# Four edge passes of a graph network on one core: tiles summed alone and joined afterwards, aggregates stored once, cyclic instruction orders

## The chip, the cores and the metric

The kernel runs on one core of a Trainium2 chip. The metric is the device time of one execution in microseconds, from the first instruction to the last; before the change it is 4206.47 us, the median of three runs (4205.41 to 4206.63). A core has five engines with instruction streams of their own: PE (matrix products; PEld is its loading of weights), DVE (vector work), ACT (activations), POOL (here small vector work and all indirect gathers and scatters) and SP (here only the issue of DMAs). They wait for each other by semaphores.

## The reference

x has 50000 rows of 256 numbers; there are 12500 edges (src, dst), sorted by dst, and a weight for each. All is fp32. Four layers follow each other, each with a residual:

```
h = relu(norm(x));  x = x + h @ W0         # W0: 256x256, zero but for the weights of the few edges with both ends under 256
h = relu(norm(x));  x = x + head(gcn(h))   # gcn: sum over edges of dinv[s] w dinv[d] h[d], plus dinv[s]^2 h[s], times W
h = relu(norm(x));  x = x + leaky(sum over edges of w(s,d) h[d] @ W + b)
h = relu(norm(x));  x = x + layer(layer(h))
   layer(h) = silu(norm((h + mean over edges of h[d]) @ W.T + b) * g + beta)
```

So a node needs four aggregates, sums over its outgoing edges of rows of the nodes at their other ends. Aggregate 2 needs x after layer 2 at those ends, which needs their aggregate 1, and so on. 12500 edges leave at most 12500 nodes with an aggregate; the others share one empty row.

## The kernel before

**Stages.** (1) Setup, to about 383 us: the edges are sorted by src on the chip; a table of node records and the matrices are made. (2) "first", to about 901 us: 14 groups of 3584 rows, x plus the first layer is written to `out`; edge records are scattered to `rec_sorted` in order of src. (3) Four edge passes, edges1 to edges4, from 901 to 2268 us, one for each aggregate. (4) "nodes", to the end: 28 groups of 1792 nodes; each node gathers the 4 KB row of its four aggregates from `table` and runs layers 2 to 4 to `out`.

**An edge pass** goes over 98 tiles of 128 edges in 7 groups of 14 tiles (EG), worked on in 7 pairs (EP); a group's tiles lie in SBUF side by side. It keeps the state of the row at the far end of each edge: edges1 gathers it from `out`, later passes load it from `state`. To it comes the aggregate that the node at the far end had in the previous pass: a gather by index R_LAST from `column[k]`, a compact copy of that aggregate. Index 12544 (NONE) is the empty row.
- edges1: gather x; copy to resid, stored as state; norm; the message is relu(norm) times R_C1.
- edges2: norm of the state again, relu plus gathered, turn, hidden product, relu, head product, add to the state (resid, stored); norm; message, turned by PE through W_sum, times R_C2. Aggregates get bias and leaky in `pre`.
- edges3: state plus gathered, stored; norm; relu times R_C3.
- edges4: norm of the state again, relu plus gathered, turn, W_av0, norm of the product, turn, silu, W_av1, times R_C3.

**The sum over edges with the same src** (add_within, add_carried, L1409 to L1421). PE spreads the tile's sources into rows (spread_sources), DVE compares (compare_sources, L1938): `same[a,b]` is 1 where edges a and b share a source, so `same @ message` gives each edge the sum over its tile. A source can run on from the tile before; `goes_on` picks those edges and the last row of the preceding tile's sums is added by a second product into the same accumulator. Tile g's sums thus need tile g-1's, copied out of the accumulator by ACT (copy_sums, L1067):

```
pe.matmul(sum_bank[g % 2][:, 0:D], same[:, g, :], message(g), start=True, stop=False)
pe.matmul(sum_bank[g % 2][:, 0:D], goes_on[:, g, :], sums[:, (g - 1) % EG, :], start=False, stop=True)
```

The last edge of a source so holds its whole aggregate. store_table (L598) writes every group's sums twice: to `column[k]`, for the next pass, and to columns k of `table`, for the node stage.

**What sets the order.** Each engine runs a list written by hand: a group has 7 or 14 slots (steps), in a slot it does its share of one pair, and POOL issues the next group's gathers in the last 7 (edges_pass, L840). SP loads a group's records (load_rec), its state, and stores. PE's accumulators are rings: two banks for turns, three for products, two for sums. A power (L818 to L822) on POOL is eps addition and then the power.

## Time and profile before

| | before |
|---|---|
| median of 3 runs | 4206.47 us |
| the profiled execution | 4206.85 us, span 4205.1 us |
| busy: PE, DVE, POOL, ACT | 3651.8, 3249.7, 2733.6, 2262.1 us (87, 77, 65, 54% of the span) |
| instructions: PE, DVE, ACT, POOL | 19345, 9593, 5640, 4487 |
| DMA | 638.85 MB, 152 GB/s in the mean |
| edges1: 901 to 1146 us | PE 142, DVE 184, ACT 36, POOL 155 us busy; DMA share 0.67; granted PE clock 0.78 |
| edges2: 1146 to 1617 us | PE 421, DVE 364, ACT 135, POOL 250; 0.47; 0.95 |
| edges3: 1617 to 1888 us | PE 146, DVE 197, ACT 36, POOL 162; 0.87; 0.75 |
| edges4: 1888 to 2268 us | PE 336, DVE 278, ACT 116, POOL 210; 0.40; 0.95 |
| nodes: 2268 to 4205 us | PE 1822, DVE 1530, ACT 1373, POOL 1411; 0.47; 0.97 |

A row of a timeline reads: start, duration, engine, line, operation, out<-in, shapes, count, and in brackets how long the engine had been idle and who released it. Each fp32 product of 256 columns stands there as two instructions, a transpose as one. A row of the windows gives the length of a stretch, each engine's busy time (and its instructions), the granted clock, the share of the 16 DMA engines' time and GB/s. A row of the groups of instructions gives the count, busy time in all and mean ns of one, then the idle time before them.

### The profile page before, as it was taken

What the parts mean: (1) busy time and instruction counts of PE and PEld (TensorE: products, weight loads), DVE (VectorE), ACT (ScalarE), POOL (GpSimd) and SP (SyncE); (2) the same over time, 40 slices, a digit from 0 to 9 for tenths busy, and PEclk for the clock granted to TensorE, in tenths of its full rate; (3) what the DMA queues carried; (4) which work ended last, traced back from release to release, by engine and by line L of the source; (5) the groups of instructions that cost most, each with busy time, mean ns of one, the idle gap of its engine ahead of it and who ended that gap; (6) DMA issues with size and microseconds to landing.
All of it is one profiled execution on the core that took longest, in us unless ns stands there. A gap on an engine that the chain in (4) does not pass through costs nothing.

```text
span 4205.1 us, 76474 instructions
## 1 busy us (share of the span) xinstructions
PE 3651.8 (87%) x19345; PEld 2940.3 (70%) x19345; DVE 3249.7 (77%) x9593; ACT 2262.1 (54%) x5640; POOL 2733.6 (65%) x4487
## 2 busy tenths in 40 slices
PE   7995999966589994567997999999999999999998
PEld 6774777744378883445886877777878777777876
DVE  8998777758778884877884878787878778887877
ACT  6773666631123331112333777777767777777776
POOL 3443888867566643656663777777767777777775
PEclk9997999987889997778998999999999999999999
DMA  1001666646735536994443444445454444444443
GB/s 38 0 0 55 211 207 210 211 137 227 253 88 153 175 123 163 246 278 103 109 105 114 158 161 161 164 157 167 157 176 153 165 168 157 166 161 162 161 165 112
DMA packets 297107, 638.85 MB, mean 152 GB/s; under 512 B 86686, under 2 KB 176725, under 8 KB 280662
## 3 DMA queue, kind: packets, MB, share of 16 engines
q1 hardware_dynamic: 212374, 380.00, 26.7%
q0 software_dynamic: 84672, 258.17, 21.0%
q8 instruction: 22, 0.36, 0.0%
q14 instruction: 39, 0.32, 0.0%
HBM read 404.34 MB, written 233.72 MB: 152 GB/s over the span
## 4 chain that ended last, share of the span: by engine, by line
PE 25%; issue 21%; POOL 18%; DVE 15%; DMA 15%; ACT 4%; DVEq 1%; POOLq 1%; SPq 0%; ACTq 0%
DMA got<-table,node_now 12%; PE bank L1490 5%; PE bank L1377 4%; POOL left L759 3%; PE bank L1420 3%; POOL got L834 2%; POOL got L888 2%; PE bank L1211 2%; PE bank L1391 2%; POOL rstd L903 2%; PE bank L1415 2%; PE bank L1405 2%; PE bank L1478 2%; DVE left L2104 2%; DVE W_mask L1656 2%
## 5 line engine op out<-in xcount | busy, mean ns | idle before, releaser
L1490 PE MATMUL bank<-W_av,turned 128*128 128x256 f32 x3136 | 822.0, 392 | 2.0 <-DVE pre L2115 1.4
L1490 PEld LDWEIGHTS bank<-W_av,turned 128*128 128x128 f32 x3136 | 563.4, 196 | 119.7 <-issue 10.6
L888 POOL DMA_INDIRECT got<-table,node_now x392 | 465.9, 1189 | 143.9 <-issue 110.5
L1077 ACT COPY got<-bank 128x256 f32<-128x256 f32 x392 | 145.8, 372 | 705.2 <-PE bank L1420 674.5
L834 POOL DMA_INDIRECT got<-column,rec_land x294 | 334.6, 1138 | 193.9 <-issue 80.8
L1478 PE MATMUL bank<-ident,left 128*128 128x128 f32 x2352 | 316.8, 282 | 98.9 <-DVE left L2083 59.6
L1517 PE MATMUL bank<-W_head,hidden 128*128 128x256 f32 x1568 | 396.1, 382 | 4.5 <-ACT hidden L1114 4.5
L1312 PE MATMUL bank<-W_mask,rows 128*128 128x256 f32 x1568 | 380.4, 386 | 0.0
L1504 PE MATMUL bank<-turned,W_gcn 128*128 128x256 f32 x1568 | 372.9, 381 | 1.4 <-ACT turned L1095 1.4
L1478 PEld LDWEIGHTS bank<-ident,left 128*128 128x128 f32 x2352 | 266.9, 144 | 150.6 <-DVE left L2083 78.2
L2083 DVE TENSOR_TENSOR left<-left,got 128x512 f32<-128x512 f32 x392 | 270.1, 689 | 83.3 <-ACT left L1124 79.4
L2089 DVE TENSOR_TENSOR skip<-rows,got 128x512 f32<-128x512 f32 x196 | 135.4, 691 | 255.2 <-DMA got<-table,node_now 254.7
L1504 PEld LDWEIGHTS bank<-turned,W_gcn 128*128 128x128 f32 x1568 | 283.7, 191 | 55.6 <-ACT turned L1095 2.0
L1095 ACT ACTIVATE turned<-bank 128x512 f32<-128x512 f32 x392 | 232.4, 593 | 164.1 <-PE bank L1478 163.7
L1517 PEld LDWEIGHTS bank<-W_head,hidden 128*128 128x128 f32 x1568 | 269.0, 192 | 72.8 <-ACT hidden L1114 6.0
L1312 PEld LDWEIGHTS bank<-W_mask,rows 128*128 128x128 f32 x1568 | 288.3, 194 | 33.8
L818 POOL TENSOR_TENSOR var_eps<-moments,eps_w 128x2 f32<-128x2 f32 x294 | 111.5, 379 | 282.7 <-DVE moments L1894 279.9
L1420 PE MATMUL bank<-got 128*128 128x256 f32 x784 | 276.3, 437 | 21.7 <-ACT got L1077 14.3
L903 POOL TENSOR_TENSOR rstd<-var_eps,minus_half 128x2 f32<-128x2 f32 x392 | 271.8, 693 | 0.0
L1211 PE MATMUL bank<-ident,rec_now 128*128 128x128 f32 x392 | 76.3, 320 | 223.4 <-DVE got L1951 215.1
L747 POOL TENSOR_TENSOR turned<-left 128x768 bf16<-128x768 bf16 x98 | 144.2, 1471 | 193.1 <-DVE turned L1625 193.1
L759 POOL DMA_INDIRECT left<-node_tab,left x196 | 203.5, 1038 | 96.3 <-issue 96.3
(242 smaller groups left out, 9716.4 us busy)
## 6 DMA issues: line engine op xcount, KB each, us to landing
got<-in_x SPq DMA_DIRECT2D x196, 256.0 KB, 3.0
out<-got SPq DMA_DIRECT2D x28, 1024.0 KB
rows<-out SPq DMA_DIRECT2D x28, 1024.0 KB, 6.4
out<-pre SPq DMA_DIRECT2D x28, 1024.0 KB
out<-got SPq DMA_DIRECT2D x28, 768.0 KB
state<-resid SPq DMA_DIRECT2D x21, 1024.0 KB
table<-got SPq DMA_DIRECT2D x21, 1024.0 KB
rows<-state SPq DMA_DIRECT2D x21, 1024.0 KB, 8.2
```

The lines of the kernel that those rows point to most:

```text
L759: nc.gpsimd.indirect_dma_start(to[:, g, :], None, node_tab, bass.IndirectOffsetOnAxis(ap=idx2[h][:, n, g:g + 1], axis=0), bounds_check=HI ...
L834: nc.gpsimd.indirect_dma_start(rows[:, g, :] if ph == "edges1" else got_e[:, g, :], None, src, bass.IndirectOffsetOnAxis(ap=rec_land[:, g ...
L888: nc.gpsimd.indirect_dma_start(got[:, g, :], None, table, bass.IndirectOffsetOnAxis(ap=node_now[:, g, N_LAST:N_LAST + 1].bitcast(I32), axi ...
L903: nc.gpsimd.tensor_tensor(rstd[:, a:b], var_eps[:, a:b], minus_half[:, a:b], ALU.pow).then_inc(power_taken[s].sem, 1)
L1095: nc.scalar.activation(turned[:, 2 * place:2 * place + 2, :], turn_bank[s][:, :] .rearrange("p (t f) -> p t f", f=D), func).then_inc(turn_ ...
L1312: last = pe.matmul(bank[2 + place % 2][:, t * D:t * D + D], x_turned[:, (2 * place + t) % EG, c * P:(c + 1) * P], W_mask[:, c, :], start=( ...
L1420: pe.matmul(sum_bank[g % 2][:, 0:D], goes_on[:, g, :], sums[:, (g - 1) % EG, :], start=False, stop=True).then_inc(summed.sem, 1)
L1478: last = nc.tensor.transpose(turn_bank[s][:, o:o + P], left[:, 2 * place + t, c * P:(c + 1) * P], ident[:, :])
L1490: last = pe.matmul(o, turned[:, 2 * place + t, c * P:(c + 1) * P], weight[:, c, :], start=(c == 0), stop=(c == 1 and bias is None))
L1504: last = pe.matmul(product_bank[1][:, m * D:m * D + D].rearrange("p (t r) -> p t r", r=P), W_gcn[:, c, m * P:(m + 1) * P], turned[:, a:a + ...
L1517: pe.matmul(o, hidden[:, c, 2 * place + t, :], W_head[:, c, :], start=(c == 0), stop=False)
L2083: v.tensor_tensor(pair_of(left, p), pair_of(left, p), pair_of(got, p, {1: 0, 2: 2}[s] * D), ALU.add).then_inc(gathered_added[s].sem, 1)
```

## The change

It rewrites stage (3) for all engines.
- **Tiles summed alone.** add_carried, `goes_on` and `rec_before` go; a pair's two tiles are summed by one product each, and ACT copies a pair at once. After each pass the open ends are mended: SP loads the last row of every tile's sums (tails), PE multiplies them by a 98x98 matrix `carries` that says which tiles run into which, POOL gathers the 98 rows to be corrected (heads), DVE adds, POOL scatters them back, and only then does the next pass gather. `carries` and the indices are found once, after edges1 (find_open_ends).
- **Aggregates stored once.** `column` goes. The next pass gathers single 1 KB cells of `table`, index 4 x R_LAST + k. edges2 also stores its sums before bias and leaky, in the fourth column, which edges4 later overwrites: mending needs them. SP clears columns 1 to 3 of `table` in the setup (7 DMAs).
- **First norm kept.** edges1 leaves scale and shift of its norm, times R_SELF, in the edge's record (keep_norm); edges2's ACT makes the relu from these and the state, without a norm. edges3 stores its relu as the state, which edges4 loads as it is.
- **Records.** All 98 tiles' records are loaded into SBUF once (rec_all); a pair picks its own (pick_record).
- **Weights by edge.** R_C1 and R_C2 are multiplied into `same` by DVE's comparison; R_C3 into ACT's copy of the sums. The message is now ACT's relu itself (relu_of_edges), where DVE normalised and multiplied. In edges2 the sum within the tile comes out turned (sum_within_turned: message as weights, `same` as moving operand), ACT copies it, and W_sum multiplies after the sum instead of before.
- **Power.** DVE adds eps; POOL keeps the power alone.
- **Cyclic orders.** Each engine has a period per pass, in which it does each of its steps for the pair that stands so many behind (edge_pair); periods run on across groups. Products have a bank each: hidden, head and within in edges2, av, silu and second in edges4.

The periods, each engine's steps in order with the number of pairs that each stands behind:
- edges1: POOL gather 0, power 2; DVE make_shift and keep_norm 5, add_eps 4, compare 3, pick_record 0, measure and aggregate 3; ACT relu 0, copy_sums 1; PE sum_within 3, spread 0.
- edges2: POOL gather 0, power 3; DVE add_eps and make_shift 4, pick_record 0, compare and add_to_relu 1, add_rows, measure and aggregate 3, add_bias and leaky 5; ACT copy_sums 5, hide 2, copy_plus_turned 1, relu_of_rows 0, copy_within 4, relu_of_edges 3; PE spread 0, sum_within_turned 4, edge_head 2, W_sum 4, edge_hidden 1, turn_plus 0.
- edges3: POOL gather 0, power 2; DVE aggregate and add_eps 3, pick_record 0, add_rows 2, make_shift and compare 3, measure 2; ACT relu 0, copy_sums 1; PE sum_within 2, spread 0.
- edges4: POOL gather 0, power 2; DVE add_to_relu 2, pick_record 0, measure, aggregate, add_eps and normalise 3, compare 1; ACT copy_plus_turned 0, copy_second 2, silu 1, copy_sums 2; PE turn_normed 3, sum_within 4, turn_plus 1, spread 0, W_av1 3, W_av0 1.

```diff
-    column = [scratch[f"column{k}"] for k in range(3)]
...
+            for k in range(7):
+                sp.dma_start(table[k * ZB * P:(k + 1) * ZB * P, D:4 * D].rearrange("(p t) f -> p t f", p=P),
+                             skip[:, NG - 3:NG, :].rearrange("p (a t) f -> p a (t f)", a=1).to_broadcast(
+                                 [P, ZB, 3 * D])).then_inc(table_cleared, 16)
...
+            sp.dma_start(rec_all[:, 0:EG, :], all_recs[:, 0:EG, :]).then_inc(all_recs_loaded[0], 16)
+            sp.dma_start(rec_all[:, EG:TILES, :], all_recs[:, EG:TILES, :]).then_inc(all_recs_loaded[1], 16)
...
+            def load_tails(ph):
+                k = EDGE_PASSES.index(ph)
+                stored = raw_stored if k == 1 else table_stored
+                for h in range(2):
+                    sp.wait_ge(stored[h].sem, stored[h].all(ph))
+                if k:
+                    sp.wait_ge(mended, k)
+                c = ENDS_IN[ph] * D
+                sp.dma_start(tails[0:TILES, :], table[0:TILES * P, c:c + D].rearrange("(t p) f -> t p f", p=P)
+                             [:, P - 1, :]).then_inc(tails_loaded, 16)
...
+            def gather_edges(ph, p, t):
+                g = 2 * p[2] + t
+                if t == 0:
+                    pool.wait_ge(*of_edge(rec_picked, ph, p))
+                    if ph == "edges1":
+                        pool.wait_ge(*of_edge(relu_ready, ph, p, EP))
+                        if used_yet(state_stored, ph, p[0]) and p[2] in (0, HALF // 2):
+                            pool.wait_ge(*of_half(state_stored, ph, p, 1))
+                    else:
+                        free = resid_ready if ph == "edges3" else plus_ready
+                        pool.wait_ge(*of_edge(free, ph, p, EP))
+                pool.sem_inc(pool_past, 1)
+                nc.gpsimd.indirect_dma_start(
+                    rows[:, g, :] if ph == "edges1" else got_e[:, g, :], None, out if ph == "edges1" else cells,
+                    bass.IndirectOffsetOnAxis(ap=idx_now[:, g:g + 1], axis=0),
+                    bounds_check=NODES - 1 if ph == "edges1" else 4 * NONE + 3).then_inc(gathered[p[2]].sem, 16)
...
+            def edge_power(ph, p):
+                a = 2 * p[2]
                 b = a + 2
+                pool.wait_ge(*of_edge(eps_added, ph, p))
+                pool.wait_ge(*of_edge(normed if ph == "edges4" else relu_ready, ph, p, EP))
+                nc.gpsimd.tensor_tensor(rstd[:, a:b], var_eps[:, a:b], minus_half[:, a:b],
+                                        ALU.pow).then_inc(rstd_ready.sem, 1)
...
+            def mend_open_ends(ph):
+                k = EDGE_PASSES.index(ph)
+                if k == 0:
+                    pool.wait_ge(ends_step, 8)
+                stored = (raw_stored, table_stored) if k == 1 else (table_stored,)
+                for s in stored:
+                    for h in range(2):
+                        pool.wait_ge(s[h].sem, s[h].all(ph))
+                c = ENDS_IN[ph]
                 pool.sem_inc(pool_past, 1)
+                nc.gpsimd.indirect_dma_start(
+                    heads[0:TILES, :], None, cells,
+                    bass.IndirectOffsetOnAxis(ap=last_at[0:TILES, c:c + 1], axis=0),
+                    bounds_check=4 * NONE + 3).then_inc(heads_gathered, 16)
+                pool.wait_ge(mended, k + 1)
+                pool.sem_inc(pool_past, 1)
+                nc.gpsimd.indirect_dma_start(
+                    cells, bass.IndirectOffsetOnAxis(ap=last_at[0:TILES, k:k + 1], axis=0),
+                    heads[0:TILES, :], None, bounds_check=4 * NONE + 3).then_inc(ends_scattered, 16)
+                pool.wait_ge(ends_scattered, 16 * k + 16)
...
+            def copy_sums(ph, p):
+                i, back, place = p
+                a = 2 * place
+                if place in (0, HALF // 2):
+                    stored = raw_stored if ph == "edges2" else table_stored
+                    if used_yet(stored, ph, i):
+                        act.wait_ge(*of_half(stored, ph, p, 1))
                 if ph == "edges2":
+                    act.wait_ge(*of_edge(weighed, ph, p))
+                    act.wait_ge(*of_edge(biased, ph, p, EP))
                 else:
+                    act.wait_ge(*of_edge(summed, ph, p))
+                if ph in ("edges3", "edges4"):
+                    for t in range(2):
+                        g = a + t
+                        done = nc.scalar.activation(sums[:, g, :], sum_bank[place % 2][:, t * D:t * D + D], ACT.Copy,
+                                                    scale=rec_now[:, g, R_C3:R_C3 + 1])
+                else:
+                    done = nc.scalar.activation(sums[:, a:a + 2, :], sum_bank[place % 2][:, :]
+                                                .rearrange("p (t f) -> p t f", f=D), ACT.Copy)
+                done.then_inc(sums_copied.sem, 1)
...
+            def sum_within_turned(ph, p):
+                pe.wait_ge(*of_edge(relu_ready, ph, p))
+                pe.wait_ge(*of_edge(same_ready, ph, p))
+                pe.wait_ge(*of_edge(summed, ph, p, 1))
+                for t in range(2):
+                    g = 2 * p[2] + t
+                    for c in range(2):
+                        o = t * D + c * P
+                        last = pe.matmul(within_bank[:, o:o + P], message(g)[:, c * P:(c + 1) * P],
+                                         same[:, g, :], start=True, stop=True)
+                last.then_inc(within_turned.sem, 1)
...
+            def carry_over(ph):
+                k = EDGE_PASSES.index(ph)
+                if k == 0:
+                    pe.wait_ge(ends_step, 5)
+                if ph in ("edges2", "edges4"):
+                    pe.wait_ge(turned_ready.sem, turned_ready.all(ph))
+                pe.wait_ge(tails_loaded, 16 * k + 16)
+                pe.matmul(bank[0][0:TILES, 0:D], carries[0:TILES, 0:TILES], tails[0:TILES, :],
+                          start=True, stop=True).then_inc(carried, 1)
...
+            def pick_record(ph, p):
+                i, back, place = p
+                if ph == "edges1" and type(i) is int and place == 0:
+                    dve.wait_ge(all_recs_loaded[0], 16)
+                if ph == "edges1":
+                    dve.wait_ge(*of_edge(norm_kept, ph, p, EP))
+                if ph == "edges2":
+                    dve.wait_ge(*of_edge(rows_relu, ph, p, EP))
+                if ph in ("edges3", "edges4"):
+                    dve.wait_ge(*of_edge(sums_copied, ph, p, EP))
+                dve.wait_ge(*of_edge(summed, ph, p, EP))
+                if used_yet(gathered, ph, i):
+                    dve.wait_ge(*of_gathers(ph, p, 1))
+                at = bass.ds(i * EG - back * EG + 2 * place, 2)
+                v.tensor_copy(rec_now[:, 2 * place:2 * place + 2, :], rec_all[:, at, :])
+                if ph == "edges1":
+                    last = v.tensor_copy(idx_now[:, 2 * place:2 * place + 2], rec_all[:, at, R_DST])
+                else:
+                    k = EDGE_PASSES.index(ph) - 1
+                    last = v.tensor_scalar(idx_now[:, 2 * place:2 * place + 2], rec_all[:, at, R_LAST], float(k),
+                                           None, ALU.add)
+                last.then_inc(rec_picked.sem, 1)
...
+            def keep_norm(ph, p):
+                i, back, place = p
+                a = 2 * place
+                at = bass.ds(i * EG - back * EG + a, 2)
+                dve.wait_ge(*of_edge(shift_ready, ph, p))
+                v.tensor_tensor(rec_all[:, at, R_DST], shift[:, a:a + 2], rec_now[:, a:a + 2, R_SELF], ALU.mult)
+                v.tensor_tensor(rec_all[:, at, R_C1], rstd[:, a:a + 2], rec_now[:, a:a + 2, R_SELF],
+                                ALU.mult).then_inc(norm_kept.sem, 1)
...
+            def mend(ph):
+                k = EDGE_PASSES.index(ph)
+                dve.wait_ge(carried, k + 1)
+                dve.wait_ge(heads_gathered, 16 * k + 16)
+                to = heads[0:TILES, :]
+                if ph != "edges2":
+                    v.tensor_tensor(to, bank[0][0:TILES, 0:D], to, ALU.add).then_inc(mended, 1)
+                else:
+                    v.tensor_tensor(to, bank[0][0:TILES, 0:D], to, ALU.add).then_inc(mend_step, 1)
+                    dve.wait_ge(mend_step, 1)
+                    v.tensor_tensor(to, to, b_sum[0:TILES, :], ALU.add).then_inc(mend_step, 1)
+                    dve.wait_ge(mend_step, 2)
+                    v.scalar_tensor_tensor(to, to, ALPHA, to, ALU.mult, ALU.max).then_inc(mended, 1)
```

## Rows read from the trace of the kernel before

**Rows 1.** Timeline of POOL, the first gathers of each pass and of the nodes.
```profile
904.41 1.06 POOL L834 DMA_INDIRECT rows<-out,rec_land  x1 [11.31 <-issue]
...
905.78 1.02 POOL L834 DMA_INDIRECT rows<-out,rec_land  x1 [0.30 <-issue]
...
1146.67 1.09 POOL L834 DMA_INDIRECT got<-column,rec_land  x1 [15.21 <-DMA column<-got]
...
1617.75 1.09 POOL L834 DMA_INDIRECT got<-column,rec_land  x1 [40.36 <-DMA column<-pre]
...
1888.85 1.08 POOL L834 DMA_INDIRECT got<-column,rec_land  x1 [15.77 <-DMA column<-got]
...
2268.54 1.09 POOL L888 DMA_INDIRECT got<-table,node_now  x1 [33.41 <-DMA table<-got]
```

**Rows 2.** Windows, one steady group of each edge pass, in order.
```profile
955.00:986.00 31.00, 20.76 (x71) 14.09 (x70) 26.32 (x87) 5.18 (x14) 22.42 (x29) 0.78 0.73 240
1229.00:1290.00 61.00, 59.10 (x312) 49.59 (x310) 52.11 (x158) 19.42 (x43) 37.50 (x50) 1.00 0.52 153
1711.00:1747.00 36.00, 25.57 (x86) 16.92 (x84) 28.80 (x90) 6.70 (x18) 23.75 (x28) 0.82 0.91 257
1997.00:2045.00 48.00, 46.83 (x252) 38.91 (x252) 39.66 (x129) 16.33 (x35) 30.01 (x43) 1.00 0.47 114
```

**Rows 3.** Timeline of PE in the second pass.
```profile
1233.55 0.60 PE L1211 MATMUL bank<-ident,left 128*128 128x128 f32 x4
1233.98 1.89 PE L1391 MATMUL bank<-turned,W_gcn 128*128 128x256 f32 x8
1235.71 1.03 PE L1405 MATMUL bank<-W_head,hidden 128*128 128x256 f32 x4
1236.57 0.27 PE L1406 MATMUL bank<-b_rows,ones_b 128*128 128x256 bf16 x1
1236.68 1.03 PE L1405 MATMUL bank<-W_head,hidden 128*128 128x256 f32 x4
```

**Rows 4.** Groups of instructions by form, one group of the second pass.
```profile
L1391 PEld LDWEIGHTS bank<-turned,W_gcn 128*128 128x128 f32 x56 | 10.1, 190 | 1.1
...
L1041 ACT ACTIVATE turned<-bank 128x512 f32<-128x512 f32 x14 | 8.4, 597 | 15.1 <-PE bank L1211 15.1
```

**Rows 5.** Groups of instructions by form, one group of the fourth pass.
```profile
L1901 DVE TENSOR_SCALAR left<-bank,moments,rstd 128x256 f32<-128x256 f32 x14 | 6.9, 534 | 2.2 <-POOL rstd L822 2.2
...
L1886 DVE BATCH_NORM_STATS2 stats<-bank 128x6 f32<-128x256 f32 x14 | 5.2, 416 | 0.0
...
L1894 DVE BATCH_NORM_AGGREGATE moments<-stats 128x2 f32<-128x6 f32 x30 | 3.6, 162 | 0.0
```

**Rows 6.** Timeline of POOL in the first pass, one pair.
```profile
968.27 1.21 POOL L834 DMA_INDIRECT rows<-out,rec_land  x1 [0.19 <-issue]
...
970.84 0.34 POOL L818 TENSOR_TENSOR var_eps<-moments,eps_w 128x2 f32<-128x2 f32 x1
971.26 0.72 POOL L822 TENSOR_TENSOR rstd<-var_eps,minus_half 128x2 f32<-128x2 f32 x1
972.17 1.21 POOL L834 DMA_INDIRECT rows<-out,rec_land  x1 [0.19 <-issue]
```

**Rows 7.** Windows: the setup, gathers alone, stores alone.
```profile
0.00:383.00 383.00, 315.98 (x2282) 252.12 (x2283) 339.91 (x1255) 255.76 (x592) 146.24 (x112) 0.96 0.05 16
...
1148.00:1164.00 16.00, 0.00 (x0) 0.00 (x0) 0.00 (x0) 0.00 (x0) 12.29 (x13) 0.50 0.64 96
...
1141.00:1146.60 5.60, 0.00 (x0) 0.00 (x0) 1.64 (x6) 0.00 (x0) 0.00 (x0) 0.73 1.04 388
```

**Rows 8.** Chain of work that ended last, in order of time: start, us, what.
```profile
1140.83 4.96 DMA column<-got
...
1634.93 4.40 DMA got<-column,rec_land
```

More of the change, by code:

```diff
@@ L700, in _ @@
             load_rows(0, 1)
-            for h in range(2):
-                store_table("edges4", EGROUPS - 1, h)
             group(0, 0, NROWS, None, True)
@@ L859, in _ @@
[L859 to L875 removed]
+            cells = table.rearrange("r (k f) -> (r k) f", f=D)
```

1170 lines of the change are left out of this document (651 added, 519 removed).

## The prediction

> **What bounds the kernel now.** I looked first for where the program spends its time, and took the first gather of each pass as the mark: the four edge passes begin at 904.41, 1146.67, 1617.75 and 1888.85 us and the node pass at 2268.54 [rows 1]. So the passes last 242.3, 471.1, 271.1 and 379.7 us, 1364.1 together; everything before and after them stays as it is, except for one block of transfers in the setup.
>
> Next I took one steady group of each pass (14 tiles of 128 edges, 7 pairs) [rows 2]. The first pass takes 31 us, with DVE busy for 26.3 of them and POOL for 22.4; the second 61 us with PE busy for 59.1; the third 36 us with the DMA engines busy 0.91 of the time, DVE for 28.8 and POOL for 23.8; the fourth 48 us with PE busy for 46.8. Two passes are thus bound by PE and two by the feeding of data. Seven periods make 217, 427, 252 and 336 us; the rest of each pass (25, 44, 19 and 44 us) is filling, draining and the wait for the last stores.
>
> **What the change does to a pair of tiles.** I price PE first. In the second pass four transposes pass in 0.43 us (1233.55 to 1233.98), a product of eight fp32 instructions in 1.73, half of one in 0.86 and a bf16 bias in 0.11 [rows 3]. Before, a pair took two turns (0.86), hidden and W_sum (3.46), head with two biases (1.95), two sums within a tile and two carried ones (4 x 0.43) and half a spread (0.22): 8.21, times 7 is 57.5 against a period of 61, so 5% lies over the bare sum. After, one turn goes, the two carried products go, and the sum within a tile comes out transposed in eight instructions of 128 columns. No row has a two-pass product of 128 columns. It costs at least eight transposes' spacing (0.86) and at most eight instructions of 256 columns (1.73). I take the weight load as what paces it, 190 ns each by the row, of which 180 don't overlap: 1.44 [rows 4]. The pair is then 0.43 + 3.46 + 1.95 + 1.44 + 0.22 = 7.50, and with the same 5% 7.85.
>
> The Trainium skill, "TensorE: Matmul & The Clock Gate", section "LDWEIGHTS (loading the stationary operand)", puts a load of 128 columns at their number over 1.2, which is 107 ns; the row's 190 for fp32 weights disagrees, unless part of it is waiting. By the page the new sum within a tile would cost 0.86 and the second pass would be some 28 us shorter.
>
> The fourth pass by the same rows: two turns 0.86, two sums 0.87, spread 0.22, two products 3.46 and two biases 0.22 make 5.63 a pair where 6.50 stood (45.5 a group, measured 48, 5.5% over). Its accumulator for W_av0 is now a single bank: the next product waits until DVE has measured, POOL has raised to the power and DVE has normalised. That loop is the product 1.95, two statistics 0.83, two aggregations 0.32, a small addition 0.17, the power 0.71 and two normalisations 1.07 [rows 5, 6] plus some 0.5 of hand-over, 5.55: as long as PE's own pair. I take 6.1 (8% over).
>
> POOL bounds the first pass after. A pair there takes 3.90 us from gather to gather (968.27 to 972.17), of which the eps addition, from 970.84 to the power at 971.26, is 0.42 [rows 6]. The addition moves to DVE: 3.48, and with one more wait 3.51, 24.6 us a group. DVE loses the copy, the normalisation, the message and the carried comparison and gains six small instructions at 0.17 (an aggregation, as narrow, takes 0.162 [rows 5]): statistics 0.83, aggregations 0.32, two comparisons 0.80 (priced like the statistics, which read PSUM too) and 1.02 are 3.0 a pair, below POOL. Its cover is thin: were the small ones 0.3, DVE would set 3.8.
>
> DMA bounds the third pass. Bare gathers follow each other in some 1.32 us a tile (1.02 and 0.30 of issue, at 905.78 [rows 1]). From `column` they kept the engines busy for 0.64 of a stretch that held nothing else [rows 7], or 0.64 x 1.32 x 14 = 11.8 us of all 16 engines for a group; as the first of them had yet to land, I take 12.6. By the reference 78% of the nodes have no outgoing edge (12500 draws out of 50000), and their edges all fetch the same empty row, which may be why; that stays with `table`. Stores alone ran at 388 GB/s [rows 7], 4.7 us for the 1.83 MB of a group. The third pass moved gather, load of rows, and three stores, 0.91 x 36 = 32.8 [rows 2]; less 12.6 and 14.2 the load is 5.9. Without the column store 28.0 remain; at 0.93 busy that is 30 us a group. POOL would allow 24.4. The gather's landing (4.40 us for the last one of a filled stretch [rows 8]) also closes a loop over three pairs (two gathers 2.6, landing, addition, statistics, power: 6 + 4.4 to 7), 3.5 to 4.3 a pair, 24 to 30 a group, the same end. The first pass needs at most 12.6 + 9.4 of DMA in 24.6 us and the second and fourth no more than before.
>
> **Ends of the passes.** Before, POOL issued a pass's first 14 gathers (18 us at 1.32) ahead of its first power. In the cyclic order PE starts after one pair: two gathers, landing and addition, 8 us. In the second pass four partial periods cost 13 us, then 45 full ones of 7.85 (353), five draining ones 21. After the last product come copy, bias and leaky, 2.0; the stores, 5.8 (before, the last store was on its way from 1140.83 and POOL's next gather began at 1146.67 [rows 1, 8]); and the mending, which is all new on the path: gather of the heads 1.1 and a landing of some 3, beside it the load of the tails and the product; DVE's addition 0.5 (1.6 with bias and leaky), the scatter 1.1 + 2.5. No row shows a scatter waited for at once; I bound its landing by 2.0 and 4.4. This makes 17 after the second pass, 14 after the fourth.
> - First: 7 x 24.6 + 21 (drain 8, store 5.5, mending 7.5) = 193; before 242.3; -49.
> - Second: 8 + 13 + 353 + 21 + 17 = 412; before 471.1; -59.
> - Third: 7 x 30 + 25 = 235; before 271.1; -36.
> - Fourth: 8 + 14 + 45 x 6.1 + 13 + 14 = 323.5; before 379.7; -56.
>
> The finding of the open ends (ten dependent small steps on DVE and PE) runs once, while the first pass's last store lands; uncovered it would cost some 4 us.
>
> **What moves elsewhere.** SP now clears three quarters of the table in the setup, 38.5 MB. At 388 GB/s that is 100 us, in a stretch of 383 us whose DMA share is 0.05 [rows 7]; it stands behind the weight loads and the first x loads on SP, and only the store of the node records, at the stretch's end, queues behind it. It is hidden unless it runs below 110 GB/s. All edge records are loaded at once, 112 packets per engine for the first group as before, the other 84 tiles under the first 24 us. The node pass reads the same table; I leave its 1937 us.
>
> The sum is -200 on the profiled execution's 4206.85 us: 4007; the median of the runs is 0.4 lower, so 4006.
>
> **Rivals.**
> 1. PE's bare sums are reached (7.50, or 6.92 with the sum at the transposes' spacing; 5.7 in the fourth) and DMA runs at 0.97: second pass -16 to -42 more, fourth -18, third -8: 3940 to 3965. For it: PE was busy for 59.1 of 61. Against: the fourth pass's loop.
> 2. A smaller gain: gathers land late in the saturated third pass, whose period stays 36 (+42), and PE stands 13% and 20% over its sums (+29 each), 4106. For it: a new in-order chain through five engines; against: each pair's data is asked for two to three pairs ahead.
> 3. Slower: banks that were rings of three are single in the second and fourth pass. If the engines fall into step, each product waits for its reader, 0.8 with hand-over where a copy takes 0.60 [rows 4]: four of them (turn, hidden, within, head) make 10.7 a pair in the second; in the fourth the loop's 3.6 and three readers make 11.6. Over the measured 8.7 and 6.9 that is +98 and +230 against -85 in the other two, near 4450; it decides from 2.0 us of exposed wait per pair on. Against it: between a product and the next into its bank PE has other work of 3.7 us (fourth) or 5.5 us (second), longer than the readers take.
> 4. The clear or the mending costs what the rest gains: no change, 4200 to 4215; that would need 200 us, ten times the mending's price.
>
> **Numbers.** Forecast (3965 to 4075) 0.60; rival 1 and beyond 0.13; rival 2 (4075 to 4198) 0.15; rival 4 0.03; rival 3 0.09. A measurement of this kernel tells 0.2%, 8 us. The range leaves out about 0.05 below 3935 and 0.15 above 4120. Faster 0.88, same 0.03, slower 0.09.
>
> **What would show it.** In the profile after: first gathers of the passes 193, 412, 235 and 324 us apart; PE busy over 0.93 in the second pass, eight-instruction sums of 1.4 us; POOL's pair at 3.5 us in the first pass without waits for DVE; DMA share over 0.9 in the third; 20 us from the last sum of a pass to the next gather. Wrong would be a PE that waits for ACT or DVE after every product, POOL idle on the power in the first pass, a first stage that begins late, or a node pass of another length.

## The result and the profile after

The changed kernel takes 3950.59 us, the median of four runs (3947.96 to 3960.29), beside 4205.94 for the kernel before on the same chip: a ratio of 0.9399, 95% interval 0.9386 to 0.9413, so 255 us less. The forecast of 4006 was 55 us too cautious. The time lies inside the range of 3935 to 4120, but below the forecast's own band (3965 to 4075): it is rival 1 that came about, to which the prediction gave 0.13.

The profiled execution took 3950.71 us. Its first gathers, on POOL's timeline (columns as in [rows 1]):

```profile
906.83 1.06 POOL L854 DMA_INDIRECT rows<-out,idx_now  x1 [12.43 <-issue]
...
1097.88 1.08 POOL L854 DMA_INDIRECT got<-table,idx_now  x1 [2.42 <-DMA table<-got,last_at]
...
1473.10 1.07 POOL L854 DMA_INDIRECT got<-table,idx_now  x1 [2.38 <-DMA table<-got,last_at]
...
1697.27 1.08 POOL L854 DMA_INDIRECT got<-table,idx_now  x1 [2.49 <-DMA table<-got,last_at]
...
2013.47 1.07 POOL L953 DMA_INDIRECT got<-table,node_now  x1 [2.46 <-DMA table<-got,last_at]
```

Subtracting neighbours gives the passes. All the gain lies in them; what stands before and after them moved by 2.4 and 1.2 us.

| us | before | forecast | after | after less forecast |
|---|---|---|---|---|
| start of edges1 | 904.4 | 904.4 | 906.8 | +2.4 |
| edges1 | 242.3 | 193 | 191.1 | -1.9 |
| edges2 | 471.1 | 412 | 375.2 | -36.8 |
| edges3 | 271.1 | 235 | 224.2 | -10.8 |
| edges4 | 379.7 | 323.5 | 316.2 | -7.3 |
| nodes | 1936.6 | 1937 | 1935.4 | -1.6 |

One steady group of each pass, and the setup, as windows of the trace after (the counterparts of [rows 2] and of the first row of [rows 7]; the columns are the stretch, its length, busy time and instructions of PE, PEld, DVE, ACT and POOL, granted clock, DMA share, GB/s):

```profile
930.00:954.00 24.00, 14.65 (x39) 9.85 (x40) 15.92 (x78) 10.18 (x20) 18.75 (x21) 0.57 0.67 230
1200.00:1249.00 49.00, 49.00 (x284) 43.01 (x283) 34.05 (x100) 31.20 (x65) 20.49 (x21) 1.00 0.60 190
1544.00:1572.00 28.00, 18.32 (x41) 10.16 (x42) 17.34 (x69) 12.49 (x28) 19.88 (x21) 0.50 0.95 255
1757.00:1798.00 41.00, 40.21 (x227) 33.77 (x227) 23.22 (x79) 19.87 (x43) 21.02 (x22) 1.00 0.47 135
0.00:383.00 383.00, 316.45 (x2283) 252.51 (x2284) 339.52 (x1255) 255.80 (x592) 146.90 (x113) 0.96 0.30 117
```

The group lengths fell from 31, 61, 36 and 48 us to 24, 49, 28 and 41; those of the third pass vary from 27.7 to 29.9 us from one group to the next, and the five in its middle, by the starts of POOL's powers, take 28.6 in the mean. In the second pass PE is busy for every microsecond of the 49. DVE, the busiest engine of the first pass before (26.3 of 31), has 15.9 of 24 left, so POOL leads there. The DMA share of the third pass went from 0.91 to 0.95 in fewer microseconds. The setup's DMA share rose from 0.05 to 0.30: that is the clear of the table, and it is hidden, since SP stores the node records at 376.77 us, where it did so at 377.15 before. No run takes a single part of the change away but the mending, so the 255 us are divided here by passes, not by parts.

### The profile page after: what moved, and what is told of

Read it like the earlier page. It is cut to its first block, busy times and chain, and to the rows that moved or that the text cites. A ratio compares the mean times of both kernels' runs of the same rounds, so it can differ in the third digit from the quotient of the medians.

```text
span 3948.9 us, 74665 instructions
## 1 busy us (share of the span) xinstructions
PE 3482.7 (88%) x18571; PEld 2800.9 (71%) x18571; DVE 2870.9 (73%) x8719; ACT 2464.7 (62%) x5983; POOL 2542.4 (64%) x4055
## 4 chain that ended last, share of the span: by engine, by line
DMA 21%; issue 20%; PE 19%; POOL 17%; DVE 16%; ACT 3%; DVEq 1%; POOLq 1%; SPq 0%; ACTq 0%
DMA got<-table,node_now 13%; DMA got<-table,idx_now 5%; PE bank L1555 4%; PE bank L1698 4%; POOL left L785 3%; POOL got L953 3%; POOL rstd L968 3%; PE bank L1368 2%; DVE left L2406 2%; DVE W_mask L1863 2%; POOL rec_sorted L795 2%; PE bank L1518 1%; PE bank L1531 1%; PE bank L1686 1%; POOL shift L976 1%
## 5 line engine op out<-in xcount | busy, mean ns | idle before, releaser
L854 POOL DMA_INDIRECT got<-table,idx_now x294 | 325.5, 1107 | 158.6 <-issue 74.0
L865 POOL TENSOR_TENSOR rstd<-var_eps,minus_half 128x2 f32<-128x2 f32 x196 | 145.8, 744 | 263.2 <-DVE var_eps L2105 261.2
L1578 PE MATMUL bank<-skip,got 128*128 128x256 f32 x588 | 242.4, 554 | 69.2 <-ACT skip L1137 48.9
L968 POOL TENSOR_TENSOR rstd<-var_eps,minus_half 128x2 f32<-128x2 f32 x392 | 271.8, 693 | 0.0
L1256 ACT ACTIVATE turned<-bank,b_cols 128x256 f32<-128x256 f32 x392 | 199.8, 560 | 103.7 <-PE bank L1686 103.7
L1069 ACT ACTIVATE got<-got,x_shift,x_scale 128x256 f32<-128x256 f32 x392 | 211.6, 589 | 62.7 <-DVE x_shift L2002 62.7
```

The costliest lines, as they stand in the source:

```text
L854: nc.gpsimd.indirect_dma_start(rows[:, g, :] if ph == "edges1" else got_e[:, g, :], None, out if ph == "edges1" else cells, bass.IndirectO ...
L968: nc.gpsimd.tensor_tensor(rstd[:, a:b], var_eps[:, a:b], minus_half[:, a:b], ALU.pow).then_inc(power_taken[s].sem, 1)
L1578: last = pe.matmul(sum_bank[p[2] % 2][:, t * D:t * D + D], same[:, g, :], message(g), start=True, stop=True)
```

## Experiments

The passes of each run in us, from first gather to first gather in its profiled execution, with the median of all its runs and the ratio to the kernel before on the same chip. Over its three profiles the unedited kernel shows 190.0 to 191.1, 375.2 to 377.1, 222.1 to 224.2 and 315.3 to 316.2 us, so a pass is known to some 2 us.

| run | median us | ratio, 95% | edges1 | edges2 | edges3 | edges4 |
|---|---|---|---|---|---|---|
| c1_control | 3948.92 | 0.9385 (0.9367 to 0.9403) | 191.1 | 377.1 | 222.9 | 315.3 |
| c1_double_within | 3994.99 | 0.9498 (0.9480 to 0.9515) | 190.4 | **414.8** | 221.1 | 317.8 |
| c1_no_mending | 3907.94 | 0.9295 (0.9271 to 0.9318) | **178.9** | **367.5** | **211.1** | **312.2** |
| c1_loads_early | 3943.39 | 0.9380 (0.9357 to 0.9404) | 187.5 | 377.4 | 218.9 | 316.3 |
| c2_extra_store | 3973.15 | 0.9449 (0.9435 to 0.9464) | 190.1 | 377.5 | **241.7** | 317.7 |
| c2_eps_on_pool | 3969.53 | 0.9440 (0.9426 to 0.9455) | **207.4** | 375.9 | 219.9 | 318.6 |
| c2_av_two_banks | 3938.68 | 0.9363 (0.9348 to 0.9378) | 191.5 | 376.6 | 223.3 | **306.1** |
| c2_best | 3935.12 | 0.9357 (0.9344 to 0.9370) | 188.0 | 373.9 | 220.0 | **308.7** |
| c3_control | 3948.52 | 0.9390 (0.9372 to 0.9407) | 190.0 | 375.6 | 222.1 | 315.5 |
| c3_eps_on_pool3 | 3947.04 | 0.9380 (0.9360 to 0.9400) | 189.4 | 379.0 | 227.4 | 317.4 |
| c3_less_store3 | 3936.09 | 0.9353 (0.9333 to 0.9374) | 190.1 | 377.3 | **211.8** | 317.1 |
| c3_loads_after | 3952.56 | 0.9403 (0.9383 to 0.9423) | 192.0 | 376.2 | 220.8 | 319.6 |

**The yardsticks.**

> The changed kernel itself, unedited, on the chip of the runs beside it. Expected 3951 us within 10 us; passes of 191, 375, 224 and 316 us from first gather to first gather, as in its first profile. It is the yardstick for the others of this group.

> The changed kernel, unedited, on the chip of the three runs beside it: 3950 us within 10, third pass 223 to 224 us.

Both times came out as expected; the third pass of c3_control is 222.1 us, 1 below.

**What the turned sum costs (c1_double_within).**

```diff
-                for t in range(2):
+                for t in (0, 1, 0, 1):
                     g = 2 * p[2] + t
...
                         last = pe.matmul(within_bank[:, o:o + P], message(g)[:, c * P:(c + 1) * P],
```

> The second pass issues each pair's eight transposed-sum matmul instructions twice (the same values into the same bank), and nothing else changes. Theory A (the pass is bound by TensorE, and such a group of eight costs what lies between its first row and the next instruction's, 0.89 us): 49 x 0.89 = 44 us more in the second pass, 375 to 419, and 3995 in all. Theory B (each instruction is paced by its 180 ns weight load as the prediction had it, 1.44 us per group, and something else in the pass gave the time back): 49 x 1.44 = 71 us more, 4021 in all. If TensorE had slack (theory C), less than 20 us more.

The second pass grew by 37.7 us, the whole by 46. PE's timeline of this run:

```profile
1385.54 1.95 PE L1544 MATMUL bank<-got,skip 128*128 128x128 f32 x16
1387.33 1.03 PE L1531 MATMUL bank<-W_head,hidden 128*128 128x256 f32 x4
...
1393.39 1.95 PE L1544 MATMUL bank<-got,skip 128*128 128x128 f32 x16
```

Sixteen instructions pass in 1.79 us (1385.54 to 1387.33), and a period is 7.85 us (1385.54 to 1393.39). The unedited kernel's is 6.95, so the eight more cost 0.90, of which some 45 full periods make 40. Theory A holds. The 1.44 of theory B would have given 71, and theory C's slack is not there.

**What the mending costs (c1_no_mending, c1_loads_early, c3_loads_after).** First the chain that ended last in the changed kernel, around the end of its first pass (start, us, what):

```profile
1081.78 3.68 DMA table<-got
1086.54 6.38 DMA got<-table,last_at
1094.46 2.49 DMA table<-got,last_at
```

The last store has landed at 1085.46, the next pass gathers at 1097.88: 12.4 us of mending, half of it the heads' way into SBUF. SP's timeline shows what else is under way then:

```profile
1085.53 0.37 SPq L667 DMA_DIRECT2D got<-table  x1
1086.01 0.84 SPq L601 DMA_DIRECT2D rows<-state  x2
```

The first is the tails, the second loads 1.8 MB, the next pass's first rows, just ahead of the heads' gather at 1086.54. The first run takes the mending out:

```diff
-                nc.gpsimd.indirect_dma_start(heads[0:TILES, :], None, cells, ...)
-                pool.wait_ge(mended, k + 1)
-                nc.gpsimd.indirect_dma_start(cells, ..., heads[0:TILES, :], None, ...)
-                pool.wait_ge(ends_scattered, 16 * k + 16)
... and with them load_tails, carry_over's product and mend
```

> The four mendings are left out: no tails load, no heads gather, no 98x98 product, no add, no scatter; runs that cross a tile edge keep their parts apart, so the output lacks that part of the sums. The waits for the last table stores stay. Theory A (the trace of the changed kernel: 12.4 us from the landing of the last store to the next pass's first gather): about 4 x 12 = 48 us less, 3903. Theory B (the prediction's price, 8 us per pass): 32 us less, 3919. Theory C (the next pass's fill needs its row loads anyway, which start at the same moment as the heads gather, so only part of the mending is exposed): 4 x 5 = 20 us less or under, 3931.

It came out 41 us shorter by the medians; the passes gave 12.2, 9.6, 11.8 and 3.1, 36.7 together. Most of the rest lies ahead of the passes, where nothing was edited: the first gather of edges1 began at 902.51 us, and over all profiles that mark lies between 902.5 and 909.5. So the price lies between A and B. The first and third passes pay A's price. After the fourth the mending is nearly covered: without it, the node gather still waited for DVE's copy of the node records, which SP loads only behind the same last stores.

```profile
1972.20 1.08 POOL L936 DMA_INDIRECT got<-table,node_now  x1 [14.56 <-DVE node_now L2341]
```

The second run moves the row loads ahead of the end of the pass, the third puts them behind the landing of the heads:

```diff
 c1_loads_early
+                    if not more and h == 0:
+                        early_rows("edges1", h)        # waits for its relu and its state store, then loads group 0
                     store_sums("edges1", i, h)
+                if not more:
+                    early_rows("edges1", 1)
...  the same in the last groups of edges2, edges3 (relu) and edges4 (nodes)
 c3_loads_after
                 load_tails(ph)
+                sp.wait_ge(heads_gathered, 16 * EDGE_PASSES.index(ph) + 16)
```

> The loads of the next pass's first rows (1.8 MB on SP's queue) are moved ahead: half or all of them go out before the last table stores of a pass instead of right after the tails load, where they stand beside the heads gather. Theory A (the heads gather lands 6.8 us after its issue because these loads occupy the DMA engines; alone it would land in about 3): 4 x 3.5 = 14 us less, 3937, with the heads landing at 3 to 4 us. Theory B (98 scattered rows take 6.8 us by themselves): heads stay at 6 to 7 us, and the time within 5 us of the control. Theory C (the moved loads delay the last stores by as much as they give back): heads at 3 to 4 us, but the last stores land 3 us later, total as the control.

> SP waits for the heads gather to land before it issues the next pass's first row loads; they are not moved ahead of the last stores. Theory A (only the collision with the heads gather matters; the rows are not waited for): the heads land in 3.3 us instead of 7.1, each pass 3 to 4 us shorter, 3936 to 3940 in all. Theory B (the rows, which now start 4 us later than the heads gather instead of beside it, are late for the first pairs of the next pass): heads at 3.3 us, but the time within 4 us of the control.

The heads' gathers (line L919 and its counterparts, four in each run), from issue to landing, in c1_control, then in c1_loads_early:

```profile
DMA to landing us min/median/max: 5.5/7.1/7.3
```
```profile
DMA to landing us min/median/max: 2.9/3.3/3.3
```

So 98 rows land in 3.3 us, about as the prediction had it (3), and the loads cost the rest. In c3_loads_after the heads also land in 3.1, but the run is no faster: there it is the scatter (L926), the next step of the chain, that meets the loads. First c1_control's scatters (L925), then those of c3_loads_after:

```profile
DMA to landing us min/median/max: 2.5/2.5/2.6
```
```profile
DMA to landing us min/median/max: 4.8/6.1/6.6
```

That gave back all that the heads had won; its theory B had the time about right (4.0 us over the control) and the place wrong: after the first pass the next gather itself comes as late as before, ahead of any wait for rows. In c1_loads_early the first and third pass are 3.6 and 4.0 us shorter, the second and fourth unchanged. Its total (5.5 us less in the median) can't be told from the control, whose interval it overlaps: theory A's mechanism is shown, its 14 us are not. In the fourth pass POOL's timeline shows where the gain went:

```profile
1954.02 1.22 POOL L864 DMA_INDIRECT got<-table,idx_now  x1 [0.30 <-issue]
1957.34 0.71 POOL L875 TENSOR_TENSOR rstd<-var_eps,minus_half 128x2 f32<-128x2 f32 x1 [2.10 <-DVE var_eps L2115]
...
1965.63 0.72 POOL L875 TENSOR_TENSOR rstd<-var_eps,minus_half 128x2 f32<-128x2 f32 x1 [4.91 <-DVE var_eps L2115]
```

SP issues the moved loads at 1954.69, beside a gather of the pass itself. DVE then waits 3.8 us for gathered rows, and two powers stand 8.29 us apart, where c1_control has 5.68 between the same two (c2_best, with the same edit, has 8.52). From the heads' gather to the first gather of the nodes it is 12.3 us in c1_control (2001.45 to 2013.76) and 8.2 here (1995.32 to 2003.56); of these 4.1 us 2.6 are lost again, and the rest is about the spread of a pass. So theory C holds for this pass in effect: the stores come later, because the gathers ahead of them do. In the second pass the load that goes out at 1422.03 stands beside the last gathers in the same way (DVE waits up to 4.6 us there, 2.4 in c1_control); how much of the gain that cost is within the spread of the pass.

**What binds the third pass (c2_extra_store, c3_less_store3, c3_eps_on_pool3).**

```diff
 c2_extra_store
                     store_sums("edges3", i, h)
+                    sp.dma_start(table_rows(RAW, i, h), sums[:, a:b, :]).then_inc(raw_stored[h].sem, 16)
 c3_less_store3
-                    sp.dma_start(state_half(i, h), skip[:, a:b, :])
+                    sp.dma_start(state[...][:, :, a:a + 1, :], skip[:, a:a + 1, :])
 c3_eps_on_pool3 (edge_power; add_eps of edges3 goes from DVE)
+                if ph == "edges3":
+                    pool.wait_ge(*of_edge(moments_ready, ph, p))
+                    nc.gpsimd.tensor_tensor(var_eps[:, a:b], moments[:, a:b, 1], eps_w[:, 0:2], ALU.add)
```

> The third pass stores its sums a second time, into the table's fourth column, which is written anew in the fourth pass: 14 x 128 KB = 1.84 MB more per group on SP's queue, with the copies into that buffer waiting for both stores. The other passes are as they were. Theory A (the third pass is bound by the DMA engines, whose busy share is 0.93 to 0.95 there: 1.84 MB at the 258 GB/s of its windows is 7.1 us per group): 7 x 7.1 = 50 us more in the third pass, 224 to 274, 4000 in all; at the 388 GB/s of a stretch with stores alone, 7 x 4.7 = 33 us, 3984. Theory B (the pass is bound by POOL's 3.4 to 3.9 us per pair or by the landing time of a gather): under 12 us more.

> The third pass's state store is cut to the first tile of each half, so 2 of 14 tiles are stored (1.57 MB less per group) and the fourth pass reads for the other tiles what the second pass left there; the instructions stay. Theory A (the third pass is bound by the DMA engines): 1.57 MB at the 255 GB/s of its windows is 6.2 us per group, 43 us less in seven groups, down to where POOL binds, 24 to 25 us per group: so 20 to 28 us less, third pass 196 to 204. Theory B (POOL binds it): under 5 us less. Theory C (the share of 0.95 counts packets that wait in a queue and the bound is shared; adding 1.84 MB cost 2.7 us per group): 1.57 MB taken away gives 2.3 us per group, 16 us less, third pass 207.

> The epsilon add goes from VectorE to POOL in the third pass alone; in the first pass the same edit cost 16 us, 0.33 us per pair. Theory A (POOL's instruction stream binds the third pass too, its work of 25 us per group filling most of the 28): 14 to 18 us more, all in the third pass. Theory B (the DMA engines bind it, and POOL has the 2 to 3 us per group that it waits to spare): under 4 us more. Theory C (both share it, POOL's wait being partly the lateness of the gathers): 5 to 13 us more.

1.84 MB more cost 18.8 us (2.7 a group over all seven, some 3.4 in the five of the middle): between A and B. 1.57 MB less gave back 10.3 (1.5 a group): less than C's 16, half of A. The addition on POOL cost 3 to 5 us of the pass, where it cost 16 in the first, and nothing in the median: near B. So the third pass is bound neither by bytes alone nor by POOL's own work alone. Windows of c1_control, then of c2_extra_store:

```profile
1547.00:1575.00 28.00, 16.39 (x42) 8.77 (x41) 17.70 (x69) 12.58 (x28) 21.35 (x21) 0.62 0.95 260
```
```profile
1546.00:1577.00 31.00, 17.94 (x42) 9.65 (x42) 17.77 (x70) 12.67 (x28) 19.01 (x21) 0.56 1.01 288
```

A share of 0.95 at 260 GB/s left room for 288. POOL's waits over five groups (155, 140, 132 and 140 us; what waited, for what: us in all, times, longest) in c2_extra_store, c1_control, c3_less_store3 and c3_eps_on_pool3:

```profile
POOL rstd L869 <- DVE var_eps L2111: 34.3, 19, 5.1
```
```profile
POOL rstd L865 <- DVE var_eps L2105: 16.3, 11, 3.6
```
```profile
POOL rstd L866 <- DVE var_eps L2106: 9.6, 11, 1.8
```
```profile
POOL var_eps L865 <- DVE moments L2101: 7.9, 7, 1.6
```

The power waits for statistics of rows that have not landed, and POOL issues the next gathers behind it. DVE's own waits for gathered rows in the first three of these stretches are 54.0, 33.2 and 20.9 us. In the fourth the addition mostly took the place of a wait. The median gather landed 7.1, 6.1, 5.2 and 5.6 us after its issue. The loop that the prediction gave in half a sentence, (6 + landing) / 3 a pair, makes 30.6, 28.2, 26.1 and, with 0.3 more in the loop, 27.8 us a group out of these medians. Between the starts of POOL's powers the five groups in the middle of the pass take 32.1, 28.8, 27.2 and 29.0 us. So the loop is 0.6 to 1.5 us short, but has the order right: more traffic lengthens the landing, and the landing the loop. It is a sum worked out afterwards, and not sharp: the other two profiles of the unedited kernel have a median of 6.3 us (28.7) at 28.5 and 28.6 a group. A run that asks for the gathers a pair earlier, which would test the loop by itself, was not made, so the loop is argued and not shown.

**POOL in the first pass (c2_eps_on_pool).** The same edit as the last one, for edges1.

> The epsilon add of the first pass goes back from VectorE to POOL, one small addition and one semaphore step more per pair there; VectorE has one instruction fewer. Theory A (the first pass is bound by POOL's instruction stream, as the prediction had it): 49 x 0.4 to 0.5 = 20 to 25 us more, 3971 to 3976, all of it in the first pass. Theory B (the pass is bound by how the gathers land, and POOL has slack in each pair): within 5 us of the control.

The first pass grew by 16.3 us, 0.33 a pair; the others moved by some 3 at most. POOL's timeline of the changed kernel, then of this run:

```profile
936.35 1.08 POOL L854 DMA_INDIRECT rows<-out,idx_now  x1 [0.19 <-issue]
937.73 1.01 POOL L854 DMA_INDIRECT rows<-out,idx_now  x1 [0.31 <-issue]
938.80 0.71 POOL L865 TENSOR_TENSOR rstd<-var_eps,minus_half 128x2 f32<-128x2 f32 x1
939.76 1.08 POOL L854 DMA_INDIRECT rows<-out,idx_now  x1 [0.25 <-issue]
```
```profile
943.61 0.21 POOL L865 TENSOR_TENSOR var_eps<-moments,eps_w 128x2 f32<-128x2 f32 x1
943.90 0.71 POOL L869 TENSOR_TENSOR rstd<-var_eps,minus_half 128x2 f32<-128x2 f32 x1
944.86 1.08 POOL L854 DMA_INDIRECT rows<-out,idx_now  x1 [0.25 <-issue]
946.25 1.02 POOL L854 DMA_INDIRECT rows<-out,idx_now  x1 [0.30 <-ACT skip L1141]
947.30 0.20 POOL L865 TENSOR_TENSOR var_eps<-moments,eps_w 128x2 f32<-128x2 f32 x1
```

A pair takes 3.41 us (936.35 to 939.76), and 3.69 with the addition (943.61 to 947.30). Theory A holds with a smaller price: 0.3, not the 0.42 of [rows 6].

**The loop of the fourth pass (c2_av_two_banks).**

```diff
-        av_bank, silu_bank, second_bank = bank[2], bank[3], bank[4]
+        av_bank, silu_bank, second_bank = bank[1:3], bank[3], bank[4]   # turns of edges4 into bank[0] alone
-edge_multiply("edges4", p, av_bank, W_av0, turned_ready, normed, 1, av_done, 1)
+edge_multiply("edges4", p, av_bank[p[2] % 2], W_av0, turned_ready, normed, same_bank_before(p), av_done, 1)
```

> In the fourth pass the product with W_av0 alternates between two PSUM banks, and the transposes ahead of it go into one bank instead of two; nothing else changes. Theory A (the chain product, measure, epsilon, power, normalise on one bank just about binds: the weight load of each pair waits 0.18 us for it): 49 x 0.1 to 0.2 = 5 to 10 us less, 3941 to 3946. Theory B (TensorE's own instructions bind the pass, and that wait only moves to another place): within 3 us. Theory C (one bank for the transposes exposes ScalarE's copy): 10 us more or over.

The fourth pass lost 9 to 10 us (306.1), theory A at its upper end. The weight load's waits in 82 us of the fourth pass (1750 to 1832), in c1_control and here:

```profile
PEld bank L1555 <- DVE left L2198: 4.6, 14, 1.2
```
```profile
PEld bank L1559 <- DVE left L2203: 0.4, 2, 0.2
```

Fourteen waits for DVE to normalise out of the one bank, one a pair, are 4.6 us; with two banks next to nothing is left. Theory B falls, and so does C. The waits are not alike: most are 0.18 us, the longest, one a group, up to 1.2. POOL's powers show why, first in c3_control (the unedited kernel, with the same 4.6 us of waits), then here:

```profile
1799.15 0.71 POOL L865 TENSOR_TENSOR rstd<-var_eps,minus_half 128x2 f32<-128x2 f32 x1 [2.10 <-DVE var_eps L2105]
...
1806.59 0.72 POOL L865 TENSOR_TENSOR rstd<-var_eps,minus_half 128x2 f32<-128x2 f32 x1 [4.06 <-DVE var_eps L2105]
...
1812.27 0.72 POOL L865 TENSOR_TENSOR rstd<-var_eps,minus_half 128x2 f32<-128x2 f32 x1 [2.12 <-DVE var_eps L2105]
```
```profile
1800.05 0.71 POOL L869 TENSOR_TENSOR rstd<-var_eps,minus_half 128x2 f32<-128x2 f32 x1 [2.07 <-DVE var_eps L2110]
...
1807.24 0.72 POOL L869 TENSOR_TENSOR rstd<-var_eps,minus_half 128x2 f32<-128x2 f32 x1 [3.82 <-DVE var_eps L2110]
...
1811.82 0.72 POOL L869 TENSOR_TENSOR rstd<-var_eps,minus_half 128x2 f32<-128x2 f32 x1 [1.02 <-DVE var_eps L2110]
```

Within a group the powers stand 5.68 us apart with one bank and some 5.64 with two. Once a group a gather is late (DVE waited 3.0 us for it in c3_control). With one bank the step is then 7.44 us, and the next is 5.68 as ever; with two it is 7.19, and the next, at 4.58, makes up for most of it. So the second bank hardly shortens the steady pair; it lets the chain catch up.

**Both improvements (c2_best).** The edits of c1_loads_early and c2_av_two_banks together.

> The two banks of the fourth pass and the earlier row loads together. If both theories A hold: 14 + 7 = 21 us less than the changed kernel, 3930. If the row loads alone count: 3937. If neither does: 3951.

3935.12 us (3931.9 to 3938.95), ratio 0.9357 (0.9344 to 0.9370), below the changed kernel's 0.9386 to 0.9413 (0.9367 to 0.9407 in its two repeats, which its interval just touches; but its slowest run, 3938.95, is below their fastest, 3944.36). The four passes together take 1090.6 us where the unedited kernel has 1103.2 to 1106.7. It beats both kernels, the one after by 13 to 15 us. How much of that is the loads' can't be told: the two banks alone came to 3938.68.

## Why the prediction was right or wrong, point by point

**Which engine binds which pass: right for three.** POOL in the first (c2_eps_on_pool), PE in the second (49.00 busy of 49) and, with the loop of the single bank close beside it, in the fourth (c2_av_two_banks). For the third the prediction named the DMA engines and, as "the same end", the loop through the landing. The runs speak for the loop, which the engines lengthen through the landing; no run tests it by itself.

**The second pass: the right engine, one term 1.6 times too large.** The step that failed is "I take the weight load as what paces it, 190 ns each by the row, of which 180 don't overlap: 1.44" [rows 4]. PE's timeline of the changed kernel:

```profile
1381.57 1.89 PE L1555 MATMUL bank<-W_sum,turned 128*128 128x256 f32 x8
1383.30 1.89 PE L1518 MATMUL bank<-turned,W_gcn 128*128 128x256 f32 x8
1385.02 0.60 PE L1368 MATMUL bank<-ident,left 128*128 128x128 f32 x4
1385.46 0.38 PE L1368 MATMUL bank<-ident,rec_now 128*128 128x128 f32 x2
1385.68 1.06 PE L1544 MATMUL bank<-got,skip 128*128 128x128 f32 x8
1386.57 1.03 PE L1531 MATMUL bank<-W_head,hidden 128*128 128x256 f32 x4
...
1388.52 1.68 PE L1555 MATMUL bank<-W_sum,turned 128*128 128x256 f32 x7
```

The eight start at 1385.68 and the next group at 1386.57: 0.89 us, the lower bound of 0.86 but for 0.03. All the other terms stand as in [rows 3]: 1.73 (1381.57 to 1383.30), 0.44, 0.22. The bare sum is then 7.50 - 1.44 + 0.89 = 6.95, and the period is 6.95 (1381.57 to 1388.52). The other part of the miss is the "5% over the bare sum", carried over from the old order (61 over 57.5 is in fact 6%): the new one has none. 45 periods of 7.85 - 6.95 = 0.90 are 40 us, nearly the whole miss of the pass (36.8; its ends took 3 more).

PEld's timeline of the same stretch has the loads of a product of 256 columns and of those eight:

```profile
1383.08 1.70 PEld L1518 LDWEIGHTS bank<-turned,W_gcn 128*128 128x128 f32 x8
...
1385.57 0.97 PEld L1544 LDWEIGHTS bank<-got,skip 128*128 128x128 f32 x8
```

The same fp32 load of 128 columns stands there with 212 and with 121 ns a load, beside products of different length. So a row of 190 was not what a load needs: eight loads and their products pass in 0.89 us, 111 ns each. By the Trainium skill, "TensorE: Matmul & The Clock Gate", section "LDWEIGHTS (loading the stationary operand)", such a load is 107 ns; the trace's 111 leaves room for that and not for 190. The prediction weighed that rule against the row of 190 and believed the row. Whether the load sets the 111 ns stays open: half of an instruction of 256 columns (1.73 / 8 / 2 = 108 ns, from the rows above) comes to the same.

**The fourth pass: the loop was seen, its price too high.** 6.1 a pair was forecast from the 5.55 of the loop and 5.63 of PE. A group takes 41 us, 5.86 a pair. The step that was off is the 8% over PE's 5.63: a steady pair takes 5.68, and the rest is the late gather once a group, which the prediction did not have and the single bank can't make up for. That is 45 x 0.24 = 11 us less than forecast, of which the ends took 4.

**The first pass: right.** 3.51 forecast, 3.41 in the rows above and 24.0 a group; DVE with its six small instructions stayed well under POOL. That the whole pass came out within 2 us is partly luck: seven groups were 4 us shorter than forecast, the ends 2 longer.

**The third pass: the size nearly right, the reason half.** 30 us a group forecast, 28.6 measured. The 28.0 us of DMA were taken as work to be done at 0.93; the runs showed that another 1.84 MB fits in for some 3 us instead of the 4.7 of [rows 7].

**The ends of the passes: too cheap by 2 to 4 us in the first, second and fourth pass.** The mending was priced at 8 us and took 12.4 where it is uncovered. The gather's landing (3) and the scatter's (2.5) were about right for an idle machine: 3.3 and 2.5. What the prediction left out is a DMA that the same edit puts beside them, the next rows on SP. Before, SP loaded these rows ahead of the pass's last stores (at 1133.36 us, with the last store to `column` at 1140.83).

**What is hidden: right.** The clear, the records and the finding of the open ends (DVE's steps from 1081.38 to 1083.52, under the last store until 1085.46) cost nothing that shows. The start of the first pass, 2.4 us later, lies within that mark's spread of 7 us. But 1.1 of it is new: from SP's load of the first records to the first gather it was 5.11 us (899.30 to 904.41) and is 6.21 (900.62 to 906.83), with a second load beside it and DVE picking the record, which the prediction left out.

**The rivals.** 1 came about in PE (6.95, the lower of its two sums) and in part in the fourth (5.86 a pair, for its 5.7). 2 fell: the third pass's group went down by 7 us. 3 fell in the second pass, where PE waits for no reader; in the fourth the mechanism exists, at 0.2 us a pair instead of 4.7 and more. 4 fell: the mending costs 37 us in the four passes, not 200.

## What to carry to other kernels

Price an instruction on a pipelined engine by the distance between starts in a row where nothing else limits it, never by the duration of the part that overlaps with its neighbour; and do not carry a margin over from an order that the change replaces. When a short chain of small DMAs is put on the critical path, look at what the other queues issue in the same microseconds, and move the large transfers ahead of the chain: behind its first step they only meet the second. Ahead of it they can still meet the last gathers of the work before, as in the fourth pass here. A DMA share of 0.95 is no proof that bytes bind; look at whether a loop waits for landings.

## What the runs showed of the hardware

- An fp32 matmul instruction of 128 columns with a new stationary operand each time passes every 111 ns at full clock (0.89 us for eight, 0.90 for eight more), no slower than the transposes beside it (0.44 us for four). Its weight load's row reads 121 ns there and 212 beside products of 256 columns.
- Two loads of 1.8 MB in all, issued beside them on another queue, stretch a gather of 98 rows from 3.3 to 7.1 us and a scatter of 98 rows from 2.5 to 6.1.
- In the third pass the DMA share read 0.95 at 260 GB/s and 1.01 at 288 with one more store: the share of 0.95 still left room for 1.84 MB a group at some 3 us, where stores alone would take 4.7 by [rows 7].
- In the first and third pass the granted clock is now 0.57 and 0.50, near the lower of its two levels (1.2 GHz), where 0.78 and 0.82 stood [rows 2]: PE has less to do there than before. Since PE does not bind them, it cost nothing that these runs show.
